# Two buffers for the residual and output rows, and the last output chunk in two halves

**Profiler page.** How to read it: one execution, slowest core, us unless ns; L and a number is a source line. 1 busy time by engine, 2 the same in 40 slices (tenths; PEclk the granted TensorE clock), 3 DMA queues, 4 the chain that set the end, 5 groups by cost and what they waited for, 6 DMA issues and landing times.

```text
span 1532.2 us, 104479 instructions
## 1 busy us (share of the span) xinstructions
PE 1454.9 (95%) x40972; PEld 1311.8 (86%) x40972; DVE 1274.7 (83%) x7840; ACT 1226.6 (80%) x8832; POOL 463.3 (30%) x1541
## 2 busy tenths in 40 slices
PE   1299999999999999999999999999999999999997
PEld 0299889998989989899989988998898989899886
DVE  6888888888888888888888888888888888888874
ACT  4788888888888888888888888888888888888862
POOL 0033333333333333333333333333333333333320
PEclk9999999999999999999999999999999999999999
DMA  9200000000000000000000000000000000000001
GB/s 361 117 4 4 4 5 4 5 5 18 5 19 4 5 18 5 18 5 18 4 5 19 4 18 4 19 5 18 5 4 19 5 18 5 19 4 5 18 4 36
DMA packets 9633, 33.07 MB, mean 22 GB/s; under 512 B 945, under 2 KB 1201, under 8 KB 7986
## 3 DMA queue, kind: packets, MB, share of 16 engines
q1 hardware_dynamic: 9138, 26.40, 4.7%
HBM read 22.20 MB, written 4.19 MB: 17 GB/s over the span
## 4 chain that ended last, share of the span: by engine, by line
PE 82%; DVE 10%; ACT 3%; DMA 3%; issue 2%; DVEq 0%; SPq 0%; ACTq 0%
PE rec L510 49%; PE ps_gate L581 11%; PE ps_up L581 10%; PE ps_y L598 10%; DVE r L801 3%; PE ps_had L547 2%; DMA wd_buf<-in_w_gate 2%; ACT t_parts L401 2%; DVE t_parts L731 2%; DVE rec L782 1%; DVE rec L762 1%; DVE wd_buf L810 1%; ACT t_full L404 1%; DVE wu_lo L700 1%; DVE wg_lo L700 1%
## 5 line engine op out<-in xcount | busy, mean ns | idle before, releaser
L510 PEld LDWEIGHTS rec<-t_parts,c_lo 128*128 128x128 f16 x16384 | 499.7, 96 | 155.1 <-ACT t_parts L401 99.8
L401 ACT ACTIVATE t_parts<-r 128x16 f16<-128x16 f32 x2048 | 425.0, 208 | 247.5 <-DVE r L801 213.7
L510 PE MATMUL rec<-t_parts,c_lo 128*128 128x32 f16 x16384 | 582.9, 177 | 24.8 <-ACT t_parts L401 22.5
L510 PE MATMUL rec<-t_parts,c_hi 128*128 128x32 f16 x16384 | 581.4, 177 | 1.9 <-DVE t_parts L731 0.8
L510 PEld LDWEIGHTS rec<-t_parts,c_hi 128*128 128x128 f16 x16384 | 496.4, 96 | 3.9 <-DVE t_parts L731 3.7
L731 DVE TENSOR_TENSOR t_parts<-t_full,t_parts 128x16 f16<-128x16 f32 x2048 | 359.2, 175 | 149.0 <-ACT t_full L404 147.3
L801 DVE TENSOR_REDUCE r<-rec 128x16 f32<-128x64 f32 x2048 | 430.1, 223 | 52.3 <-PE rec L510 13.2
L404 ACT ACTIVATE t_full<-r 128x16 f32<-128x16 f32 x2048 | 408.4, 199 | 0.0
L933 POOL TENSOR_TENSOR p_terms<-p_terms,track 128x96 f32<-128x96 f32 x256 | 98.9, 386 | 337.3 <-ACT p_terms L416 337.3
L598 PE MATMUL ps_y<-wd_buf,hid_hi 128*128 128x512 f16 x512 | 193.7, 379 | 0.2 <-ACT hid_hi L441 0.2
L939 POOL TENSOR_TENSOR r_rest<-p_terms,r_terms 128x96 f32<-128x96 f32 x256 | 99.1, 387 | 230.6 <-ACT r_terms L420 219.3
(11 more groups left out here) (114 smaller groups left out, 2312.5 us busy)
## 6 DMA issues: line engine op xcount, KB each, us to landing
raw<-in_w_down SPq DMA_DIRECT2D x2, 2048.0 KB, 12.8
track<-in_w_up SPq DMA_DIRECT2D x1, 4096.0 KB, 18.7
wd_buf<-in_w_gate SPq DMA_DIRECT2D x1, 4096.0 KB, 27.7
x_res<-in_x_rows SPq DMA_DIRECT2D x16, 256.0 KB, 3.5
out_rows<-y_sb SPq DMA_DIRECT2D x16, 256.0 KB, 2.2
track<-in_x_state SPq DMA_DIRECT2D x1, 3840.0 KB, 13.9
wd_buf<-in_coupling SPq DMA_DIRECT2D x1, 1024.0 KB, 5.5
track<-in_x_state SPq DMA_DIRECT2D x1, 256.0 KB, 2.7
```

The costliest lines, as they stand in the source:

```text
L401: act.activation(t_parts[:, i % 2, 2 * x:2 * x + 2, 0, :], half(r[:, i, :], x).rearrange("p (k b) -> p k b", b=B), ACT.Tanh, scale=AQ[i] / ...
L510: done = pe.matmul(wide[h][:, 0:copies, 0:moving, o:o + B], w[:, kt, a * P:(a + 1) * P], src.broadcast_to((P, copies, moving, B)), start=( ...
```

**Timings so far.**

| what | value |
|---|---|
| median of 3 runs | 1534.39 us |
| the profiled execution's own time | 1533.99 us |
| span in its profile | 1532.2 us |
| TensorE matmuls busy | 1454.9 us (95%) |
| VectorE busy | 1274.7 us (83%) |
| ScalarE busy | 1226.6 us (80%) |
| granted TensorE clock, mean | 0.997 of full |
| share of TensorE in the chain that ended last | 82% |
| `x_res` load, 256 KB, issue to landing, median of 16 | 3.5 us |
| `out` store, 256 KB, issue to landing, median of 16 | 2.2 us |
| VectorE idle ahead of `y_sb` additions, put down to the `x_res` load | 2.7 us in 2 places |

**Reference program.**

```python
def rk4_step(q, p, drive):            # four evaluations, each tanh(q) @ coupling.T
    ...
    return clip(q_next, -20, 20), clip(p_next, -20, 20)

def ffn(h):                           # h: all states, 2048 rows of 512
    h = fwht(h * SU_ug) / 64
    h = silu(h @ W_gate.T * s_gate) * (h @ W_up.T * s_up)      # 2048 wide
    h = fwht(h * SU_dp) / 64
    return h @ W_down.T * (Wscale_dp * 64)

out = x + ffn(scan(rk4_step, x))      # x, out: 8 x 256 x 512, float32
```

**Modification.**

`x_res` and `y_sb` get two buffers, used by even and odd chunks, with a semaphore for each. SyncE loads the first two chunks' residual rows at the start, and chunk `c + 2`'s after chunk `c` is sent. The last chunk is scaled and added in two parts of 256 columns in place of 16 of 32, and each half is sent as soon as it is there.

```diff
+LAST_PARTS = 2
-        x_res = sb("x_res", [P, N])
-        y_sb = sb("y_sb", [P, N])
+        x_res = sb("x_res", [P, 2, N])
+        y_sb = sb("y_sb", [P, 2, N])
...
-            for c in range(CHUNKS):
-                rows = slice(c * ROWS, (c + 1) * ROWS)
-                if c:
-                    sp.wait_ge(y_ready, Y_PARTS * c)
-                sp.dma_start(x_res[:, :], x_rows[rows, :]).then_inc(x_in, 16)
+            def load_rows(c):
+                sp.dma_start(x_res[:, c % 2, :], x_rows[c * ROWS:(c + 1) * ROWS, :]
+                             ).then_inc(x_in[c % 2], 16)
+
+            load_rows(0)
+            load_rows(1)
+            for c in range(CHUNKS - 1):
                 sp.wait_ge(y_ready, Y_PARTS * (c + 1))
-                sp.dma_start(out[rows, :], y_sb[:, :]).then_inc(out_done, 16)
-            sp.wait_ge(out_done, 16 * CHUNKS)
+                sp.dma_start(out[c * ROWS:(c + 1) * ROWS, :], y_sb[:, c % 2, :]
+                             ).then_inc(out_done[c % 2], 16)
+                if c + 2 < CHUNKS:
+                    load_rows(c + 2)
+            last_rows = slice((CHUNKS - 1) * ROWS, CHUNKS * ROWS)
+            for part in range(LAST_PARTS):
+                cols = slice(part * N // LAST_PARTS, (part + 1) * N // LAST_PARTS)
+                sp.wait_ge(y_ready, Y_PARTS * (CHUNKS - 1) + part + 1)
+                sp.dma_start(out[last_rows, cols], y_sb[:, (CHUNKS - 1) % 2, cols]
+                             ).then_inc(out_done[(CHUNKS - 1) % 2], 16)
+            sp.wait_ge(out_done[CHUNKS % 2], 16 * (CHUNKS // 2))
+            sp.wait_ge(out_done[(CHUNKS - 1) % 2], 16 * (CHUNKS // 2 - 1 + LAST_PARTS))
...
-            def output(c, part):
+            def output(c, part, width=Y_COLS):
...
                 if part == 0:
-                    dve.wait_ge(x_in, 16 * (c + 1))
-                    if c:
-                        dve.wait_ge(out_done, 16 * c)
-                dve.tensor_tensor(y_sb[:, cols], y_ffn[:, cols], x_res[:, cols],
+                    dve.wait_ge(x_in[c % 2], 16 * (c // 2 + 1))
+                    if c > 1:
+                        dve.wait_ge(out_done[c % 2], 16 * (c // 2))
+                dve.tensor_tensor(y_sb[:, c % 2, cols], y_ffn[:, cols], x_res[:, c % 2, cols],
                                   ALU.add).then_inc(y_ready, 1)
...
-                        for part in range(Y_PARTS):
-                            output_scaled(CHUNKS - 1, part)
-                        for part in range(Y_PARTS):
-                            output(CHUNKS - 1, part)
+                        for part in range(LAST_PARTS):
+                            output_scaled(CHUNKS - 1, part, N // LAST_PARTS)
+                        for part in range(LAST_PARTS):
+                            output(CHUNKS - 1, part, N // LAST_PARTS)
```

More of the change, by code:

```diff
@@ L275, in build @@
                                  "pfrom3_ready", "pacc_ready", "praw_ready")]
-        had_done, xhi_ready, xlo_ready, yffn_ready, y_ready, x_in, out_done = [
-            sem(n) for n in ("had_done", "xhi_ready", "xlo_ready", "yffn_ready", "y_ready", "x_in",
-                             "out_done")]
+        had_done, xhi_ready, xlo_ready, yffn_ready, y_ready = [
+            sem(n) for n in ("had_done", "xhi_ready", "xlo_ready", "yffn_ready", "y_ready")]
+        x_in = [sem("x_in_0"), sem("x_in_1")]
+        out_done = [sem("out_done_0"), sem("out_done_1")]
         gate_done, up_done, sil_ready, hid_ready, hidhi_ready, hidlo_ready, hidhi_used, \
@@ L840, in hidden_low, with output_scaled @@
                                   ALU.subtract).then_inc(hidlo_ready, 1)
-            def output_scaled(c, part):
-                cols = slice(part * Y_COLS, (part + 1) * Y_COLS)
+            def output_scaled(c, part, width=Y_COLS):
+                cols = slice(part * width, (part + 1) * width)
                 if part == 0:
```

**After the run.** Run time stayed within half a per cent, down by 0.27%.

The changed kernel takes 1530.32 us (median of 10 runs, 1529.97 to 1531.08); the kernel before, timed beside it, takes 1534.36 us (1533.75 to 1534.99). That is 4.04 us less, a ratio of 0.9973 with a 95% interval of 0.9965 to 0.9982. The forecast was 1530.7 us (1529.7 to 1531.7).

A forecast was written before the change was run, and what follows sets the result against it. TensorE and the recurrence set the pace over most of the span, which the change leaves alone. Gains near the end, 3.27 + 0.41 = 3.7 us, give 1534.39 - 3.7 = 1530.7 us, range 1529.7 to 1531.7 us.

The forecast's parts named there:

- the 0.2% that the forecast took as its line: Whole kernel: 0.2% is 3.07 us; chances 0.76 faster by over it, 0.22 within it, 0.02 slower by over it.
- The tail's VectorE work and wait: Last chunk, after the last matmul: 1.33 us wait goes, four 256-column operations remain; store issued some 3.27 us sooner.
- the late load: Tail: the residual rows' load could only start once chunk 14 was through the single buffer, a wait of 1.33 us.
- TensorE's stall: At VectorE's 1.34 us wait at 1497.97 us: two `hid` steps take 4.39 us, not 3.98; two buffers give back 0.41 us.
- The last store: End of the kernel: landing left as it was; a half-sized store takes no longer, perhaps 0.1 us less.
- The forecast's way to lose: 256 recurrent steps: say 20 ns more each, 5 us, about 1536 us; slower by over 0.2% had chance 0.02.

**Why the prediction came out right, and where it was off.**

The kernel became 4.04 us faster (0.9973 of the time, interval 0.9965 to 0.9982), against 3.7 us forecast. The main cause is the serial tail of the last chunk: from its first scaling to its last addition it took 4.71 us and takes 1.43 us, 3.28 us less, as the wait for residual rows is gone and 4 wide operations stand for 32 narrow ones. 0.41 us more come from a place some 27 us earlier, where TensorE no longer stalls. By the medians the gain is 0.26%, past the 0.2% that the forecast took as its line; the interval reaches down to 0.18%.

- **The tail's VectorE work and wait (forecast 3.27 us, traced 3.28 us).** The price of a 256-column operation was taken from another such operation of the same trace, 0.34 us until the next one starts and 0.42 us to completion; four of them come to 1.44 us, and 1.43 us were traced. With two buffers of each kind but the 32 narrow operations kept, the wait was gone and the tail took 3.28 us, so the width is worth the other 1.85 us. From start to start one operation takes 0.10 us for 32 columns and 0.34 us for 256, so about 1.08 ns for a column and 0.06 to 0.07 us for each instruction: 28 instructions fewer are about 1.8 us. The Trainium skill, "Vector Engine (DVE) Microarchitecture Reference", section "Measured stream behaviour on trn2", gives 1.04 ns for a column and some 75 ns for each instruction; this trace, with 1.08 ns and 60 to 70 ns, is close to it.
- **The wait and the width are worth more together.** The forecast put the wait and the width into one sum, which is right only when both are changed. Apart, two buffers with narrow operations took 1.38 us off the stretch from the first scaling to the end of the span, and wide operations with one buffer each 1.15 us; together 3.40 us, 0.87 us more than the 2.53 us of the two. With one buffer each and wide operations, the load of the last residual rows landed 2.9 us after the first scaling, as before, and when the scalings in front of it got 0.91 us shorter the wait grew from 1.33 to 2.25 us.
- **The second output buffer was needed, and the forecast didn't price it.** It said that with two buffers the rows are there in time, and named the late load alone as the wait. With two buffers for the residual rows and one for the output, the additions of the last chunk waited 1.25 us for the store of the chunk before, and the kernel took 1531.66 us, 1.34 us more than with both. The sum came out right because the change has both; the reason given was half of it, and with two buffers for the residual rows alone the kernel ended 1 us above the 1530.7 us that the forecast gave.
- **TensorE's stall (forecast 0.41 us, traced 0.41 us).** VectorE's wait of 1.34 us for residual rows, some 34 us before the end of the span, held back the operation (`hid`) that frees a PSUM bank for the next matmuls. TensorE's slack took up most of it, and 0.41 us stayed. From one and the same tile, the `hid` operation at 1495.17 us before and 1495.39 us after, to the last chunk's first scaling it is 29.86 us before and 29.44 us in all four kernels with two buffers for residual rows; with one buffer each and wide operations it stays at 29.90 us.
- **The last store (forecast "as it was", perhaps 0.1 us less).** This step was slightly off in its reason. The first half's issue was said to be over when the second half is ready; the second half was ready at 1526.26 us, and its issue began at about 1526.34 us. The half-sized store then needed 2.26 us to the end of the span in place of 2.44 us. From the end of the last addition to the end of the span it was 2.46 us and is 2.34 us, about 0.1 us less. With everything else as changed but a single store for the last chunk, that kernel's trace is 0.15 us longer from the first scaling on.

Together the traces show 3.82 us from that `hid` tile to the end of the span (37.03 to 33.21 us). The 0.2 us between this and the 4.04 us of the medians is within the scatter: the interval of the ratio holds 2.8 to 5.4 us. The forecast's way to lose, dearer recurrent steps through new addresses and semaphores, isn't there: TensorE is busy for 1454.9 us in both, and the `hid` tile, behind all 256 steps, comes at 1495.17 us before and 1495.39 us after. That is far from 5 us later, and less than the scatter of the six traced kernels there (1494.76 to 1496.67 us), whose latest two had the lower granted clock early on (0.95 and 0.93 of full between 100 and 200 us, against 0.97).

**What to carry to other kernels.**

- A single buffer that costs nothing in a steady pipeline can cost at its end: 14 chunks had no wait for their residual rows while the bodies were long, but when the bodies shrank from recurrence and feed-forward to feed-forward alone, and when the last chunk's parts stood in a row, the same chain of store, load and addition came out twice. Read the last waits, not the median load.
- Narrow parts that fill gaps elsewhere should be made wide where nothing is left to fill. Price the wide form by an operation of that width in the same trace, and ask what it will then wait for: the time saved ahead of a transfer that lands at a fixed time is handed to the wait.
- A wait names one releaser. Before taking it away, list the other semaphores that the instruction waits for, and when each of them would have come; here the second by itself still held the additions for 1.25 us once they were ready earlier.

**What the runs showed of the hardware.**

- Two stores of 128 KB, with rows of 1 KB and issued 0.39 us apart, moved at about 290 to 390 GB/s at their height and dipped to 144 GB/s between them, 21 slices of 0.05 us in all; one store of 256 KB, with rows of 2 KB, moved in 16 slices. So a cut of the last store gave back most of its head start of 0.35 us. Whether the shorter rows or the gap between the issues does it, no run separates.
- A half-sized store landed 1.7 to 1.8 us after its issue and a whole one 2.0 us; the bytes began to move some 0.8 us after the issue in either. For the whole store that leaves about 1.2 of the 2.0 us in which no bytes move: 0.8 us ahead of the first, and some 0.4 us behind the last (0.80 us in motion). The Trainium skill, "DMA: Bandwidth & Descriptors", section "Anatomy of one DMA — SWDGE (gpsimd) path", puts a fixed cost of about 2.0 us and bytes over 436 GB/s on a transfer issued by GpSimd, which these stores, issued by SyncE, are not. By its rate 128 KB less is an estimate of 0.3 us, near the 0.2 to 0.3 us seen.
- TensorE's matmuls of one inner tile left VectorE a slack: a wait of 0.32 us cost nothing, one of 1.34 us cost 0.41 us, and one of 1.38 us (one buffer each, wide end) 0.46 us. The slack is thus about 0.9 us, an estimate from 1.34 - 0.41 and 1.38 - 0.46.
